# The global row's softmax and output two steps earlier, and the constants loaded ahead of the running maxima

**Trace summary.** How to read it: one execution, slowest core, us unless ns; L and a number is a source line. 1 busy time by engine, 2 the same in 40 slices (tenths; PEclk the granted TensorE clock), 3 DMA queues, 4 the chain that set the end, 5 groups by cost and what they waited for, 6 DMA issues and landing times.

```text
span 893.9 us, 23608 instructions
## 1 busy us (share of the span) xinstructions
PE 800.2 (90%) x8467; PEld 613.3 (69%) x8467; DVE 630.2 (71%) x1901; ACT 559.7 (63%) x1558; POOL 559.5 (63%) x820
## 2 busy tenths in 40 slices
PE   5999998999899989989999889999999889887496
PEld 2777766667677665667777557777775568786496
DVE  3799956447999755568998463689993755887453
ACT  2878884338788854267888643678887434465264
POOL 3658885544488856474888663527886754767344
PEclk8999998999999999999999999999999999997599
DMA  2300001332000012421000006100000060501331
GB/s 67 108 18 3 3 13 43 110 93 82 4 3 3 13 36 68 138 87 33 4 3 3 22 1 202 53 32 4 3 4 2 1 202 1 213 3 54 92 105 32
DMA packets 38596, 43.84 MB, mean 49 GB/s; under 512 B 7163, under 2 KB 33882, under 8 KB 38346
## 3 DMA queue, kind: packets, MB, share of 16 engines
q1 hardware_dynamic: 18348, 19.40, 7.2%
q10 hardware_dynamic: 17860, 18.19, 6.5%
q0 software_dynamic: 2272, 4.74, 1.7%
HBM read 20.70 MB, written 21.59 MB: 47 GB/s over the span
## 4 chain that ended last, share of the span: by engine, by line
PE 62%; DVE 22%; issue 5%; POOL 5%; ACT 3%; DMA 2%; SPq 0%; POOLq 0%; DVEq 0%; ACTq 0%
PE bank L1416 7%; DVE p L1128 6%; PE bank L1587 5%; DVE nmx L1119 5%; PE bank L1711 4%; PE bank L1636 4%; PE bank L1712 4%; PE bank L1525 4%; PE bank L1660 4%; PE bank L1536 3%; PE bank L1590 3%; PE bank L1750 2%; PE bank L1759 2%; PE bank L1639 2%; PE bank L1383 2%
## 5 line engine op out<-in xcount | busy, mean ns | idle before, releaser
L610 POOL TENSOR_TENSOR p<-p 128x384 f16<-128x384 f32 (+1 forms) x320 | 285.0, 911 | 93.8 <-ACT p L807 85.4
L805 ACT ACTIVATE p<-bank 128x384 f32<-128x384 f32 (+1 forms) x384 | 170.7, 451 | 48.1 <-PE bank L1639 32.2
L1119 DVE TENSOR_REDUCE nmx<-bank 128x1 f32<-128x384 f32 (+1 forms) x384 | 190.2, 510 | 13.9 <-PE bank L1590 9.4
L807 ACT ACTIVATE p<-bank 128x384 f16<-128x384 f32 (+1 forms) x320 | 144.5, 452 | 0.0
L1636 PE MATMUL bank<-stack 103*128 103x128 bf16 x1056 | 143.5, 220 | 1.0 <-ACT stack L819 1.0
L1639 PE MATMUL bank<-bandb,idb 128*128 128x128 bf16 x672 | 134.5, 220 | 0.0
L1660 PE MATMUL bank<-vst,p 128*128 128x49 bf16 x2112 | 115.3, 185 | 14.9 <-DVE p L1128 13.3
L1587 PE MATMUL bank<-stack 100*128 100x384 bf16 (+1 forms) x384 | 120.3, 313 | 7.2 <-DVE nmx L1119 2.8
L1660 PEld LDWEIGHTS bank<-vst,p 128*128 128x128 f16 x2112 | 89.1, 97 | 31.9 <-DVE p L1128 18.8
L1636 PEld LDWEIGHTS bank<-stack 103*128 103x128 bf16 x1056 | 87.7, 98 | 21.5 <-issue 14.3
L1590 PE MATMUL bank<-bandb,idb 128*128 128x128 bf16 x672 | 100.5, 219 | 0.0
(11 more groups left out here) (248 smaller groups left out, 1798.3 us busy)
## 6 DMA issues: line engine op xcount, KB each, us to landing
xs<-zrow ACTq DMA_DIRECT2D x8, 2193.0 KB, 12.5
xt<-xs SPq DMA_DIRECT2D x23, 129.0 KB
w2s<-in_w SPq DMA_DIRECT2D x4, 576.0 KB
mwbs<-in_mwb SPq DMA_DIRECT2D x1, 2064.0 KB, 10.0
mw2s<-in_mw SPq DMA_DIRECT2D x1, 2048.0 KB, 13.8
lnrow<-in_lnr SPq DMA_DIRECT2D x4, 480.0 KB
stack<-mtr SPq DMA_DIRECT2D x96, 3.0 KB
w1b<-in_w SPq DMA_DIRECT2D x4, 291.0 KB
```

Source lines behind the costliest of these rows:

```text
L610: nc.gpsimd.tensor_tensor(p2[:, u % RING, 0:w], p32[:, u % RING, 0:w], p1[:, u % RING, 0:w], ALU.subtract).then_inc(p2_pool, 1)
L805: ins = nc.scalar.activation(p32[:, s % RING, 0:w], ps[2 + s % 3][:, 0:w], ACT.Exp)
L807: ins = nc.scalar.activation(p1[:, s % RING, 0:w], ps[2 + s % 3][:, 0:w], ACT.Exp)
L1119: nc.vector.tensor_reduce(nmx[:, vn % 3, h:h + 1], nat_bank(v)[:, 0:w], AX.X, ALU.max, negate=True).then_inc(max_done, 1)
```

**Timings so far.**

- median of 3 runs: 895.05 us (892.56 to 895.66)
- profiled execution: 895.66 us, span 893.9 us
- mean granted clock of TensorE: 0.967
- TensorE (PE) busy: 800.2 us, 90%
- VectorE (DVE) busy: 630.2 us, 71%
- ScalarE (ACT) busy: 559.7 us, 63%
- GpSimd (POOL) busy: 559.5 us, 63%
- chain that ended last: PE 62%, DVE 22%, issue 5%, POOL 5%

**Reference program.**

```python
B, S, D, H, W, L = (2, 1024, 192, 12, 128, 2)
...
sb = jnp.einsum('bhnqd,bhnkd->bhnqk', qb, kb)      # band: 3 blocks of 128 keys for each block of queries
...
probs = jax.nn.softmax(jnp.concatenate([sg, sb_flat], axis=-1), axis=-1)
...
qg = q[:, :, g]                                    # g = (0,)
sfull = jnp.einsum('bhgd,bhsd->bhgs', qg, k) + ...
og = jnp.einsum('bhgs,bhsd->bhgd', jax.nn.softmax(sfull, axis=-1), v)
out = out.at[:, :, g].set(og)
out = out.transpose(0, 2, 1, 3).reshape(b, s, d)
return out @ Wo.T + bo
```

**Modification.** The reductions, exponentials, normalisation, transposes and splits of the global row get other step numbers, and both halves of a reduction or an exponential stand in one step. The product with v is spread over four steps with two blocks each, instead of two steps with four. In round 0 the constants are issued between the round's weights and the pieces of the maxima. No operation is added or removed.

```diff
@@ -499,15 +499,15 @@
                         sp.wait_ge(ln_out, at(ln_out, 0))
                         sp.wait_ge(resid_ready, at(resid_ready, 0))
                     load_rest(l)
+                    if rnd == 0:
+                        for dst, src in consts:
+                            sp.dma_start(dst, src).then_inc(const_in, 16)
                     for n in range(NB):
 
                         for i, piece in enumerate((m_hi, m_mid, m_lo)):
                             sp.wait_ge(piece, at(piece, n + 1))
                             sp.dma_start(stack[R_MAX + i:R_MAX + i + 1, 0:H, blk(n)],
                                          mtr[:, n % 2, i, :]).then_inc(m_in[n % 2], 16)
-                    if rnd == 0:
-                        for dst, src in consts:
-                            sp.dma_start(dst, src).then_inc(const_in, 16)
                     if rnd + 1 < B * L:
                         sp.wait_ge(v_mm, at(v_mm, NB))
                         load_qkv(1 - l)
@@ -765,15 +765,14 @@
 
 
                     def step(s):
-                        if s == ROW + 14:
+                        if s == ROW + 13:
 
                             act.wait_ge(f_max, at(f_max, 1))
                             nc.scalar.activation(pfull[:, 0, 0:CH], ps[0][0:H, :], ACT.Exp, bias=fst[:, 0:1],
                                                  accum_out=fst[:, 1:2]).then_inc(f_exp, 1)
-                        if s == ROW + 15:
                             nc.scalar.activation(pfull[:, 0, CH:T], ps[1][0:H, :], ACT.Exp, bias=fst[:, 0:1],
                                                  accum_out=fst[:, 2:3]).then_inc(f_exp, 1)
-                        if s == ROW + 18:
+                        if s == ROW + 16:
                             act.wait_ge(ft_mm, at(ft_mm, 1))
                             nc.scalar.activation(f12[:, :, 0, :], ps[0][:, 0:NB * H].rearrange("p (n h) -> p n h", h=H),
                                                  ACT.Copy).then_inc(f1_ready, 1)
@@ -1076,16 +1075,15 @@
 
                             dve.wait_ge(f_mm, at(f_mm, 1))
                             nc.vector.tensor_reduce(fst[:, 2:3], ps[0][0:H, :], AX.X, ALU.max, negate=True)
-                        if s == ROW + 13:
                             ch.link(nc.vector.tensor_reduce(fst[:, 3:4], ps[1][0:H, :], AX.X, ALU.max, negate=True))
                             nc.vector.tensor_tensor(fst[:, 0:1], fst[:, 2:3], fst[:, 3:4], ALU.min).then_inc(f_max, 1)
-                        if s == ROW + 16:
+                        if s == ROW + 14:
                             dve.wait_ge(f_exp, at(f_exp, 2))
                             ch.link(nc.vector.tensor_tensor(fst[:, 3:4], fst[:, 1:2], fst[:, 2:3], ALU.add))
                             ch.link(nc.vector.reciprocal(fst[:, 3:4], fst[:, 3:4]))
                             nc.vector.tensor_scalar(pfull[:, 1, :], pfull[:, 0, :], fst[:, 3:4], None,
                                                     ALU.mult).then_inc(f_norm, 1)
-                        if s == ROW + 19:
+                        if s == ROW + 17:
                             dve.wait_ge(f1_ready, at(f1_ready, 1))
                             nc.vector.tensor_tensor(f12[:, :, 1, :], ps[0][:, 0:NB * H].rearrange("p (n h) -> p n h", h=H),
                                                     f12[:, :, 0, :], ALU.subtract).then_inc(f2_ready, 1)
@@ -1537,13 +1535,13 @@
                                          start=h == 0, stop=h == H - 1)
                             if h == H - 1:
                                 ins.then_inc(f_mm, 1)
-                        if s == ROW + 18:
+                        if s == ROW + 16:
                             pe.wait_ge(f_norm, at(f_norm, 1))
                             for n in range(NB):
                                 ins = nc.tensor.transpose(ps[0][:, n * H:(n + 1) * H], pfull[:, 1, blk(n)], idf[0:H, 0:H])
                             ins.then_inc(ft_mm, 1)
                         for n in range(NB):
-                            if s != ROW + 20 + n // 4:
+                            if s != ROW + 18 + n // 2:
                                 continue
                             if n == 0:
                                 pe.wait_ge(f2_ready, at(f2_ready, 1))
```

**Effect.** New time over old: 1.0073, so slower.

The changed kernel took 902.82 us (median, 900.16 to 903.98) against 896.07 us before in the same comparison: ratio 1.0073, 95% interval 1.0046 to 1.0099. By the ratio that is 6.5 us slower. The prediction was 897.0 us, range 893.5 to 899.5, and the measured time lies above that range. The profiled execution took 904.72 us, span 902.9 us, mean granted clock 0.959 (before 895.66 us, 893.9 us, 0.967).

The account below looks back on a forecast made before the run. The prediction took TensorE to bound the kernel where the change acts, the last fifteen steps of each round. It summed 895.05 + 1.8 (softmax, four rounds) + 0.3 (constants) to about 897.0 us, range 893.5 to 899.5.

Parts of the forecast that it names:

- the constants' issue time: SyncE's queue, round 0: seventeen constants at 0.43 us and a gap each, issued from 43.3 us, end near 51.5 us.
- the 0.3 us for the wait: Opening of round 0: block 0's last score piece, ready at about 53.4 us, is hardly delayed; 0.3 us added.
- a dip only in the softmax stretch: After the softmax idle time: granted clock 0.50 for a few microseconds, the same dip expected after the change.
- softmax term: Global row's softmax: transposes start about 0.55 us earlier, TensorE idles about 1.4 us; 0.45 us lost per round, 1.8 over four.
- The last scores: Step 93: the last output matmuls still stand ahead of its scores, so the chain behind them begins no earlier.
- The rival of a clock that stays up: Softmax stretch: denser order keeps the clock up, up to 2 us back per round, about 889.5 us; chance of faster 0.13.

**Why the prediction was wrong.**

**The main cause.** The change made the kernel 6.5 us slower (ratio 1.0073) because the seventeen loads of constants now stand ahead of small copies that are due soon. These copies bring each block's row maxima, in three pieces, to the operand `stack` of TensorE's transposed scores. On SyncE's queue, which issues in program order, the constants held the first piece back from 46.49 to 58.34 us, and TensorE stood idle for 5.53 us at step 0 of round 0, its first transposed scores, until the pieces had landed. With the constants moved alone the kernel took 901.0 us, ratio 1.0066; with the softmax moved alone 897.43 us, ratio 1.0012.

**The step that failed: the constants' issue time, and with it the 0.3 us for the wait.** The prediction took 0.43 us and a gap for each constant, which is what most of them take at the old place, and so an end near 51.5 us; as the last piece of block 0 is ready only at about 53.4 us, it added 0.3 us for the whole move. The constants ended at 58.30 us, and with the constants moved alone the cost was 5.9 us by the ratio. The runs show why:
- Even at the old place, long after the weights, the seventeen issues took 9.0 us, not 8.2: one took 1.32 us. At the new place, right behind the weights, they took 13.8 us. There the issue of `dcol`, a load of 0.5 KB, took 4.49 us instead of 0.59 us, and another constant 1.50 us. Of the 6.8 us by which the forecast end was missed, `dcol` alone makes 4.1. They also started 1.2 us later, as the weight loads ended at 44.46 instead of 43.29 us. That end varies from one execution to the next, though: 43.93 us with the softmax moved alone, where the constants are not in the way.
- `dcol` stalls behind `wcb`, a load whose tile has 97 rows. In the last two full microseconds of the stall the DMA share was 0.07 and 0.06, about one engine of sixteen, at 23 to 24 GB/s. With the constants moved alone and `wcb` cut into 96 rows and one, the issue of `dcol` took 0.44 instead of 4.92 us, the wait at step 0 shrank from 5.14 to 1.74 us and the ratio from 1.0066 to 1.0039 (the two intervals overlap). With all such loads of weights and constants cut, the constants stood ahead of the pieces and cost nothing that shows: 0.9993 (0.9970 to 1.0015). The Trainium skill, page DMA: Bandwidth & Descriptors, section Why a DMA increments its semaphore by 16 and not by 1, says that a load is spread over the largest number of engines up to 16 that divides its slowest dimension; 97 is prime, so that is one engine. The traces agree: the share was 0.06, one engine in sixteen, and `dcol` took 0.44 us once there were 96 rows and one.
- The three pieces have little slack. The first two were ready by 46.5 and 50.2 us and take about 0.75 us each to issue, so the last, ready at 53.4 us, is on time only if the constants are out by about 51.9 us (an estimate from these numbers). The forecast end of 51.5 us left 0.4 us of room. Where the constants were out at 53.3 us (`wcb` cut) or at 53.1 us (the two largest weight loads of the round behind the pieces instead of ahead), TensorE waited 1.74 us, and the ratios were 1.0039 and 1.0035.

**A term that was left out: the clock behind the wait.** After 5.53 us of idle time the granted clock was 0.50 (1.2 of 2.4 GHz) until past 64 us, and the way from step 0 to step 72, the first score of the global row, took 65.58 instead of 64.10 us. Those 1.5 us belong to the cost of the wait. The prediction priced a dip only in the softmax stretch, where it was there already.

**The softmax term was right in kind; its size is not settled.** The prediction said that putting the transposes ahead of the two steps that had filled the wait costs more than the earlier normalisation gives, 0.45 us a round. A softmax stretch, from the last score of the global row to the first matmul of the output's column sum, usually went from 15.1 to 15.4 us, 0.3 us a round. The softmax moved alone measured 1.1 us over the run by the ratio, with an interval from -0.16% to +0.40% that holds both zero and the 1.8 us forecast. In round 0 the transposes came 2.81 instead of 3.66 us behind the combined maximum, 0.85 us earlier and not 0.55, and TensorE idled 1.05 us ahead of them, not 1.4. The last scores began no earlier, as forecast, since the output matmuls still stood ahead of them: in round 1 they came 11.58 instead of 11.24 us behind the last score of the global row.

**The rival of a clock that stays up** did not come. It held that the denser order avoids the slow clock behind the idle time and gives back up to 2 us a round (its terms add up to 889.2 us, not the 889.5 us given). In all four softmax stretches of the changed kernel, and of the kernel with the softmax moved alone, output matmuls ran at the slow clock. Of these eight stretches five took 15.4 us and three 16.5 to 16.6 us. In the six profiled executions with the old order, 19 of 24 stretches took 15.0 to 15.1 us, one 16.1 us, and four 13.6 us; in these four the granted clock stayed at 1.00. So a dip costs about 1.5 us, and the old order was at times spared it where the new one was not in eight stretches. Whether the new order makes the dip surer or longer, or this is chance, stays open; the measured times show no more than the 1.1 us.

**What adds up.** The two parts measured alone, 5.9 and 1.1 us by their ratios, make 7.0 us against 6.5 us for both, well within the intervals. Of the 9.0 us between the two spans of the profiled executions, 6.5 us are there by step 72 of round 0. Another 3.0 us come between the ends of the softmax stretches of rounds 2 and 3: 1.6 us where the clock fell to 0.83 over ten microseconds of the projections, early in round 3, which the kernel before passed at 1.00, and 1.4 us in the softmax stretch of round 3 itself (16.52 against 15.12 us). The first of these lies where the change altered nothing, and the medians show only 6.5 to 6.8 us in all.

**What to carry to other kernels.**

A load's issue time can depend far more on its queue at that moment than on the load (`dcol` took from 0.35 to 7.65 us): before putting loads ahead of something due, read the issues that already stand at that place, above all which one takes microseconds and what stands right before it. Small copies that engines wait for inside the pipeline should not queue behind loads that are needed only long after them. Where a tile has one row too many (96 weights and one bias), try loading the odd row separately: the load of 97 rows ran like one on a single DMA engine, and cut in two it held up nothing.

**What the runs showed of the hardware that was not expected.**

- A load of 97 rows stalls the issue behind it, not its own. `w1b` (291 KB) took 0.28 us to issue and the next load 5.2 to 5.9 us in round 0, whether that was 576 KB or 1.5 KB. With 96 rows and one row apart, the next issue took 0.40 us. `lnrow`, which had taken 6.2 to 6.8 us in every round of the kernel before, took 0.54 us. What makes the queue wait at the next load, and not at its own, the traces do not show.
- What a stall behind `wcb` costs depends on the queue: `dcol` took 0.59 us on a quiet one, 1.46 us about 11 us after the weights, 4.49 and 4.92 us right behind them, and 7.65 us where it came another 7 us earlier. That fits one engine that still had earlier 97-row loads to finish, which is argued and not shown.
- The same wait can bring a slow clock or not: TensorE idled 1.74 us at step 0 in two kernels. Behind it the granted clock was 0.50 from 58 to 60 us in one (step 0 to step 72: 65.52 us) and 1.00 in the other (64.11 us).
- Relieving the queue made little difference to the time of the kernel where nothing waited for it: with every 97-row load of weights and constants cut, and the constants out 16 us sooner than in the changed kernel, the ratio was 0.9993.
